# Four-layer graph network on one core: a convolution moved in the scan, other tile counts and weight loads in the second attention, x moved in and out in pieces

## The edit

It has these parts:

- scan: both halves of the second chunk's convolution are issued ahead of the loop, and the addition of a chunk's output to `x` comes one step later (9 for 8);
- second attention: three mask tiles for two, three X tiles for four, `cj` lies in the tile of `srcn`, and the weight and bias of the fusing projection are loaded from the attention's block, behind the first head's masks; `x` is read back first in the block of the projection;
- `x` comes in as four DMAs, each with a semaphore of its own, with the identity second in the queue; the wait for the last read of `x` is moved from the end of `layer3_turn` to the first addition of the last GRU stage; `x` is stored chunk by chunk in that stage, and the stage that stored it is gone.

```diff
@@ -79,6 +79,8 @@
         self.adj_even = self.sem("adj_even")
         self.adj_odd = self.sem("adj_odd")
         self.s_again = self.sem("adj_again")
+        self.s_x_in = [self.sem("x_loaded%d" % c) for c in range(NC)]
+        self.s_out = self.sem("out_stored")
         self.steps = Steps(None, self.sem("dve_steps"))
         self.rstd, self.shift = self.sb(ctx, "x_rstd", [P, NB]), self.sb(ctx, "x_shift", [P, NB])
         self.act_waits = self.sem("act_waits_carried")
@@ -216,15 +218,17 @@
 
         @block.sync
         def _(sp):
-            sp.dma_start(k.x[:, :, :], io["x"].rearrange("(b p) f -> p b f", p=P)).then_inc(s_load, 16)
-            sp.dma_start(k.ident[:, :], io["ident"]).then_inc(s_load, 16)
-            sp.wait_ge(s_load, 32)
+            for c in range(NC):
+                sp.dma_start(k.x[:, chunk_of(c), :], io["x"].rearrange("(b p) f -> p b f", p=P)[:, chunk_of(c), :]).then_inc(k.s_x_in[c], 16)
+                if c == 0:
+                    sp.dma_start(k.ident[:, :], io["ident"]).then_inc(s_load, 16)
+            sp.wait_ge(s_load, 16)
 
         @block.vector
         def _(v):
             v.memset(k.zeros[:, :], 0.0)
             v.memset(k.eps[:, :], EPS)
-            v.wait_ge(s_load, 32)
+            v.wait_ge(s_load, 16)
             v.tensor_copy(k.ident_b[:, :], k.ident[:, :]).then_inc(s_const, 1)
 
 
@@ -297,6 +301,7 @@
 
                 for c in range(NC + 3):
                     if c < NC:
+                        v.wait_ge(k.s_x_in[c], 16)
                         moments(v, k.x, st, mv, c, s_st, c, s_mv)
                     if 1 <= c <= NC:
                         v.wait_ge(s_std, c)
@@ -784,6 +789,8 @@
                     mm.then_inc(s_y, 1)
 
                 steps(0)
+                conv(1, 1, range(KC))
+                conv(1, 0, range(KC))
                 for q in range(NC):
                     more = q + 1 < NC
                     for n in range(DS):
@@ -799,13 +806,8 @@
                                 total(g - 1)
                         if n == 0 and q == 0:
                             skip(0)
-                            conv(1, 1, range(KC))
-                        if n == 1 and q == 0:
-                            conv(1, 0, (0, 1))
                         if n == 0 and q and more:
                             conv(q + 1, 0, (2, 3))
-                        if n == 2 and q == 0:
-                            conv(1, 0, (2, 3))
                         if n == 3 and more:
                             project(q + 1)
                         if n == 5 and more:
@@ -998,7 +1000,7 @@
                     scan(g)
                     if n == 1 and q:
                         gate(q - 1)
-                    if n == 8 and q:
+                    if n == 9 and q:
                         add_out(q - 1)
                     if g:
                         weigh(g - 1)
@@ -1127,12 +1129,14 @@
         of_heads = dict(zip(("edge", "inverse", "scale", "descale", "linear", "near", "far"), (per_head[:, n, :] for n in range(7))))
         pick = k.sb(ctx, "l2_pick", [P, H2], BF16)
         layer2_project(k, w, V, ad, srcn, nd_rows, of_heads, pick)
-        cj = k.sb(ctx, "l2_cj", [P, NB, H2])
+        cj = srcn
         bj = k.sb(ctx, "l2_bj", [P, NB, H2])
         layer2_maxima(k, w, ad, srcn, rows, of_heads, cj, bj)
         hout = k.sb(ctx, "l2_hout", [P, NB, D])
-        layer2_attend(k, of_heads, V, ad, rows, nd_rows, hout, pick, cj, bj)
-        layer2_fuse(k, hout)
+        fw = load_weights(k, ctx, [("L2_fuse_WT", [D, D]), ("L2_fuse_b", [P, D])])
+        s_fw = k.sem("l2_fuse_weights")
+        layer2_attend(k, of_heads, V, ad, rows, nd_rows, hout, pick, cj, bj, fw, s_fw)
+        layer2_fuse(k, hout, fw, s_fw)
 
 
 def layer2_project(k, w, V, ad, srcn, nd_rows, of_heads, pick):
@@ -1392,12 +1396,12 @@
                     pe.transpose(ro[:, ds(b * P, P)], rn[:, b, :], k.ident_b[:, :]).then_inc(s_rt, 1)
 
 
-def layer2_attend(k, of_heads, V, ad, rows, nd_rows, hout, pick, cj, bj):
+def layer2_attend(k, of_heads, V, ad, rows, nd_rows, hout, pick, cj, bj, fw, s_fw):
 
 
     with ExitStack() as ctx:
         LEAKY_ON_VECTOR = (0, 0, 1, 0, 0, 1, 0, 1)
-        PR, XR, ER, BR = 3, 4, 3, 2
+        PR, XR, ER, BR = 3, 3, 3, 3
         NU = H2 * UNITS
         ND0 = k.sb(ctx, "l2_ND", [P, N])
         ND = (ND0[:, :], k.x[:, :, :].rearrange("p b f -> p (b f)"))
@@ -1443,6 +1447,10 @@
                         sp.wait_ge(s_add, 2 * (G - BR + 1))
                         sp.wait_ge(s_bt[G % BR], 16 * (G // BR))
                     sp.dma_start(BT[:, G % BR, :], k.masks[jb]).then_inc(s_bt[G % BR], 16)
+                    if G == NB:
+                        for n in fw:
+                            sp.dma_start(fw[n][:, :], k.io[n] if len(k.io[n].shape) > 1 else k.io[n].partition_broadcast(P)).then_inc(s_fw, 16)
+                sp.wait_ge(s_fw, 16 * len(fw))
 
             @block.tensor
             def _(pe):
@@ -1585,10 +1593,10 @@
                 divide(H2 - 1)
 
 
-def layer2_fuse(k, hout):
+def layer2_fuse(k, hout, fw, s_fw):
 
     with ExitStack() as ctx:
-        w = load_weights(k, ctx, [("L2_fuse_WT", [D, D]), ("L2_fuse_b", [P, D]), ("L2_ln_g", [P, D]), ("L2_ln_b", [P, D])])
+        w = load_weights(k, ctx, [("L2_ln_g", [P, D]), ("L2_ln_b", [P, D])])
         s_w = k.sem("l2f_weights")
         hoT = k.sb(ctx, "l2_hoT", [P, N])
         y = k.sb(ctx, "l2_y", [P, NB, D])
@@ -1605,9 +1613,9 @@
 
             @block.sync
             def _(sp):
+                sp.dma_start(k.x[:, :, :], k.x_kept).then_inc(k.s_x_kept, 16)
                 for n in w:
-                    sp.dma_start(w[n][:, :], k.io[n] if len(k.io[n].shape) > 1 else k.io[n].partition_broadcast(P)).then_inc(s_w, 16)
-                sp.dma_start(k.x[:, :, :], k.x_kept).then_inc(k.s_x_kept, 16)
+                    sp.dma_start(w[n][:, :], k.io[n].partition_broadcast(P)).then_inc(s_w, 16)
                 sp.wait_ge(s_w, 16 * len(w))
                 sp.wait_ge(k.s_x_kept, 32)
 
@@ -1615,10 +1623,10 @@
             def _(pe):
                 for b in range(NB):
                     pe.transpose(tr[:, b // 4, ds(b % 4 * P, P)], hout[:, b, :], k.ident[:, :]).then_inc(s_tr, 1)
-                pe.wait_ge(s_w, 16 * len(w))
+                pe.wait_ge(s_fw, 16 * len(fw))
                 for b in range(NB):
                     pe.wait_ge(s_hoT, b // 4 + 1)
-                    pe.matmul(yp[:, b // 4, ds(b % 4 * P, P)], hoT[:, ds(b * P, P)], w["L2_fuse_WT"][:, :], start=True, stop=True).then_inc(s_y, 1)
+                    pe.matmul(yp[:, b // 4, ds(b % 4 * P, P)], hoT[:, ds(b * P, P)], fw["L2_fuse_WT"][:, :], start=True, stop=True).then_inc(s_y, 1)
 
             @block.scalar
             def _(act):
@@ -1668,7 +1676,7 @@
 
                 def biased(c):
                     v.wait_ge(s_y, 4 * c + 4)
-                    v.tensor_tensor(y[:, chunk_of(c), :], yp[:, c, :].rearrange("p (b f) -> p b f", f=D), row(w["L2_fuse_b"][:, :], 4), ALU.add).then_inc(s_yb, 1)
+                    v.tensor_tensor(y[:, chunk_of(c), :], yp[:, c, :].rearrange("p (b f) -> p b f", f=D), row(fw["L2_fuse_b"][:, :], 4), ALU.add).then_inc(s_yb, 1)
                     v.wait_ge(s_yb, c + 1)
                     moments(v, y, st, mv, c, s_st, c, s_mv)
 
@@ -1946,6 +1954,14 @@
         with k.block() as block, ExitStack() as pctx:
             gp = k.ps(pctx, tag + "gp", [P, 2, 4, CH])
 
+            @block.sync
+            def _(sp):
+                res = k.io["out"].rearrange("(b p) f -> p b f", p=P)
+                for c in range(NC):
+                    sp.wait_ge(s_add, 4 * (c + done) + 4)
+                    sp.dma_start(res[:, chunk_of(c), :], k.x[:, chunk_of(c), :]).then_inc(k.s_out, 16)
+                sp.wait_ge(k.s_out, 16 * NC)
+
             @block.tensor
             def _(pe):
                 for c in range(NC + 1):
@@ -2009,6 +2025,8 @@
 
                 def add(c):
                     v.wait_ge(s_tr, c + done + 1)
+                    if c == 0:
+                        v.wait_ge(k.s_x_stored, 32)
                     for b in range(4):
                         xb = k.x[:, 4 * c + b, :]
                         v.scalar_tensor_tensor(xb, gp[:, c % 2, 3, ds(b * P, P)], dg[:, 4 * c + b:4 * c + b + 1], xb, ALU.mult, ALU.add).then_inc(s_add, 1)
@@ -2477,7 +2495,6 @@
         def _(sp):
             sp.wait_ge(s_tr, NB)
             sp.dma_start(k.x[:, :, :], k.x_kept).then_inc(k.s_x_stored, 16)
-            sp.wait_ge(k.s_x_stored, 32)
 
         @block.tensor
         def _(pe):
@@ -2489,16 +2506,6 @@
             for c in range(NC):
                 act.wait_ge(s_tr, 4 * c + 4)
                 act.activation(esT[:, ds(c * CH, CH)], tr[:, c, :], ACT.Copy).then_inc(s_c, 1)
-
-
-def stage_store(k):
-    s_out = k.sem("out_stored")
-    with k.block() as block:
-
-        @block.sync
-        def _(sp):
```

(3 more changed lines are left out.)

## The program it belongs to

```python
h = relu(layernorm(x)); x = x + L0(h, adj)      # dense attention from x itself
h = relu(layernorm(x)); x = x + L1(h, adj)      # graph convolution, then a state-space scan
h = relu(layernorm(x)); x = x + L2(h, adj)      # 8-head graph attention
h = relu(layernorm(x)); x = x + L3(h, adj)      # 3-head signed attention with GRU cells

# L1, the scan: x is 2048 x 128, 256 inner channels, 16 states
xconv = sum(xpad[k:k+L] * conv_w[:, k] for k in range(4)) + conv_b
u = silu(xconv); dbc = u @ w_xp
dt = softplus(dbc[:, :8] @ w_dt + b_dt)
# per token: hst = exp(dt*A) * hst + dt*B*u;  y = hst @ C
y = (ys + u * D_skip) * silu(z); return y @ w_out

# L2, the second attention: 8 heads of 16
attn = a_src[:, None, :] + a_dst[None, :, :] + adj[:, :, None] * edge_W[:, 0] + edge_b
attn = softmax(leaky(where(adj > 0, attn, -inf)), axis=1)
y = einsum('ijh,jhd->ihd', attn, h).reshape(n, 128) @ fuse_W.T + fuse_b
y = relu(layernorm(y) * ln_g + ln_b)

# L3, its last step
node_output = gru_cell(edge_support, h, ...)
return de[:, None] * edge_output + dn[:, None] * node_output
```

## The kernel as it stood

| what | value |
|---|---|
| median of 3 runs | 1908.71 us (1907.74 to 1912.02) |
| profiled execution, its own time | 1913.94 us |
| its span | 1912.1 us |
| mean granted TensorE clock | 0.94 |
| busy: TensorE / VectorE / ScalarE / GpSimd | 1514.6 / 1433.3 / 1228.5 / 214.7 us |
| second attention, ScalarE: leaky x160, exponentials x160 and x96 | 193.6 + 161.3 + 114.3 us |
| second attention, VectorE: X x256, leaky x96 | 317.8 + 124.1 us |
| load of a mask tile, 512 KB: issue to landing, median | 3.3 us |
| store of 256 KB (adj_bf): issue to landing, median | 2.0 us |

### Its profile

One profiled execution on the slowest core, in us unless ns is written; L12 is line 12 of the kernel. 1 busy time (PEld: TensorE's weight loads), 2 busy tenths in 40 slices (PEclk: granted clock), 3 DMA queues, 4 the chain that ended last, 5 costly groups with the idle time before them and its releaser, 6 DMA issues. The chain is left out here.

```text
span 1912.1 us, 19907 instructions
## 1 busy us (share of the span) xinstructions
PE 1514.6 (79%) x6700; PEld 619.0 (32%) x6700; DVE 1433.3 (75%) x1659; ACT 1228.5 (64%) x1424; POOL 214.7 (11%) x112
## 2 busy tenths in 40 slices
PE   5998868776678886588888788857977679999985
PEld 3664323332232223222222222224532233434332
DVE  4335379989749999788989988966756758787863
ACT  6666656664459995599999999952128724444432
POOL 0000048867200000000000000010002000000000
PEclk9999989999989998799999999986989979999998
DMA  7205422222222220344444444423446335555531
GB/s 276 102 1 200 182 61 70 65 67 69 66 89 88 88 88 23 132 143 166 161 164 160 144 165 165 143 72 114 175 164 200 99 110 176 159 171 166 174 101 44
DMA packets 83036, 239.24 MB, mean 125 GB/s; under 512 B 10531, under 2 KB 14766, under 8 KB 79086
## 3 DMA queue, kind: packets, MB, share of 16 engines
q1 hardware_dynamic: 82934, 237.96, 37.0%
HBM read 201.03 MB, written 36.90 MB: 124 GB/s over the span
## 5 line engine op out<-in xcount | busy, mean ns | idle before, releaser
L1511 ACT ACTIVATE l_ps<-l_X,l_ad,l_per_head 128x1024 f32<-128x1024 f32 x160 | 193.6, 1210 | 20.1 <-DVE l_X L1547 4.8
L2283 PE MATMUL l_acc<-l_W,l_hW 128*128 128x512 f32 x384 | 187.7, 612 | 12.5 <-DVE l_W L2423 6.1
L2372 ACT ACTIVATE l_U<-l_ps,l_e 128x1024 f32<-128x1024 f32 x96 | 106.9, 1114 | 138.7 <-PE l_ps L2272 138.7
L1477 PE MATMUL l_acc<-l_E,l_V 128*32 128x512 f32 x1024 | 136.4, 604 | 63.5 <-ACT l_E L1520 44.2
L1304 ACT ACTIVATE l_t<-l_masked,l_ad 128x1024 bf16<-128x1024 f32 x180 | 181.1, 1258 | 0.0
L977 DVE TENSOR_TENSOR_SCAN l_hs<-l_dA,l_state,l_dBu 128x512 f32<-128x512 f32 x128 | 157.1, 1270 | 19.5 <-ACT l_dA L899 9.8
L1522 ACT ACTIVATE l_E<-l_ps 128x1024 f32<-128x1024 f32 x160 | 161.3, 1008 | 9.4 <-PE l_ps L1466 9.4
L2423 DVE TENSOR_TENSOR l_W<-l_U,adjT 128x1024 f32<-128x1024 f32 x96 | 117.5, 1224 | 62.3 <-ACT l_U L2372 61.9
L1554 DVE SCALAR_TENSOR_TENSOR l_ps<-adjT,l_per_head,l_X 128x1024 f32<-128x1024 f32 x96 | 124.1, 1292 | 48.5 <-ACT l_E L1520 43.1
L714 POOL TENSOR_TENSOR l_dBu<-adjT,l_bc 128x1024 f32<-128x1024 f32 x64 | 150.4, 2356 | 66.0 <-DVE l_hs L977 51.2
L1466 PE MATMUL l_ps<-l_BT,ident_b 128*128 128x512 bf16 x512 | 152.9, 380 | 0.0
(11 more groups left out here) (370 smaller groups left out, 2680.5 us busy)
## 6 DMA issues: line engine op xcount, KB each, us to landing
l_BT<-adj_masks SPq DMA_DIRECT2D x128, 512.0 KB, 3.3
l_mk<-l_masks SPq DMA_DIRECT2D x96, 512.0 KB, 3.6
adjT<-in_adjT SPq DMA_DIRECT2D x16, 1024.0 KB, 6.9
l_bc<-l_b_rows SPq DMA_DIRECT2D x64, 256.0 KB, 3.1
l_masks<-l_mk SPq DMA_DIRECT2D x32, 512.0 KB, 3.7
adj_bf<-l_adj_b SPq DMA_DIRECT2D x32, 256.0 KB, 2.0
adj_masks<-l_mask SPq DMA_DIRECT2D x16, 512.0 KB, 2.9
l_BT<-l_masks SPq DMA_DIRECT2D x16, 512.0 KB, 4.0
```

What stands on the lines that cost most here:

```text
L1477: mm = pe.matmul(acc[ds(c * 32, 32), :], V[:, ds((jb * H2 + h) * VW, 32)], E[:, (2 * G + c // 2) % ER, ds(c % 2 * CH, CH)], start=jb == 0, ...
L1511: act.activation(ps[:, g % PR, :, :].rearrange("p q c -> p (q c)"), X[:, g % XR, :], ACT.Prelu, bias=ad[:, jb, h:h + 1], scale=of_heads["e ...
L2283: mm = pe.matmul(acc[:, q, :], hW[:, jb, :], W[:, g % 2, ds(q * CH, CH)], start=jb == 0, stop=jb == NB - 1, skip_group_check=True)
```

## A guess before measuring

Each touched place was taken to have its own last wait, summed singly: 4.3 + 3.5 + 4.3 + 4.4 + 2.2 + 4 = 22.7 us, less 2 for new waits, gives 1888 us; 8 times in 10 between 1881 and 1897.

## Timing with the edit

Run time went down by 1.6%.

The median went from 1909.02 us (4 runs, 1907.74 to 1912.02) to 1882.22 us (4 runs, 1878.91 to 1884.15). The ratio of the runs is 0.9836, with a 95% interval of 0.9808 to 0.9864; on 1908.71 us that is 1877.4 us, 31 us less than before. The profiled execution of the kernel before (1913.94 us) took longer than each of those four runs, and that of the changed one (1878.91 us) was the shortest of its four, so the spans differ by 35.0 us, somewhat more than the ratio says.

The account below looks back on a forecast made before the run.

Parts of the forecast that it names:

- six terms: Gains: scan 4.3, second attention 3.5, projection after it 4.3, last gate stage 4.4, start 2.2, end 4 us.
- The 2 us taken off for new waits: Loop and queue: 2 us subtracted from the summed gain of 22.7 us for new waits there.
- The convolution ahead of the loop: Scan after the second chunk's convolution: VectorE's 4.36 us idle for decay factors goes, about 4.3 us gained.
- Three mask tiles: Second attention: of TensorE's 28.8 us mask waits only 9.4 us lateness reaches the exponentials; perhaps 3.5 us back.
- three X tiles: Second attention: fewer X tiles cost nothing, as VectorE's pauses (48.5 us) are for exponentials from three PSUM tiles.
- The feared loss of 32 us with the fourth X tile: Second attention: without that cushion 32 runs of eight tiles lose 1 us each, giving 1921 us; slower overall 0.04.
- The projection's weights beneath the attention: Projection after second attention: TensorE starts 4.38 us earlier without waiting for weights, all behind follows; 4.3 us gained.
- The moved wait for x: Last gate stage: ScalarE's 4.67 us wait for x moves to the first addition, ten microseconds later; 4.4 us gained.
- x in pieces: Start: identity queued behind a quarter of x, 2.2 us gained; end: smaller last store lands sooner, 4 us gained.

Follow-up runs that it names:

- the fifth: Changed kernel with the addition of a chunk's output to x back at step 8 of the scan; median 1889.80 us, ratio 0.9866 to the kernel before.

## Afterwards

### Why the forecast was right in direction and too small

The forecast was 1888 us, a gain of 20.7, with a range down to 1881. The median, 1882.22 us, lies at the low edge of the range, and the time by the ratio, 1877.4 us, a gain of 31.3, below it.

**The main cause of the miss: the addition of a chunk's output to x, one step later in the scan.** The forecast summed six terms and gave this edit none, though the diff has it. In the kernel before, VectorE waited for TensorE's output projection ahead of that addition three times, 6.5 us in total and up to 3.3 us at once. VectorE sets the scan's pace (busy 172.67 of 189 us over the later three chunks), so waits there lengthen the scan. With that one line changed and all else as before, the kernel took 0.32% less (ratio 0.9968, interval 0.9952 to 0.9983), 6.1 us, and the scan in its trace 4.8 us less. With the line put back in the changed kernel, 5.7 us of the gain went by the ratios, whose intervals overlap, and the scan took 8.4 us longer, part of it at a lower granted clock. The 6.1 us are more than half of the 10.6 by which the forecast fell short. The cue was there to read: a row of waits by VectorE on the projection, in a stage that this engine paces. The Trainium skill, page "TensorE: Matmul & The Clock Gate", in the table at its head, gives VectorE a strictly first-in first-out queue; the trace agrees, as the next step's ready product started only after the waiting addition.

**The 2 us taken off for new waits: not lost.** The scan's first three steps kept their pace within 0.1 us in the changed kernel, and TensorE waited for no mask behind the first one.

**The convolution ahead of the loop (forecast 4.3 us): right.** With it put back in the loop, the scan took 4.5 us longer, 4.2 of them at the fourth step, where VectorE had idled 4.36 us. TensorE took 9.2 us for both halves, at a granted clock of 0.77, but in time when VectorE was still making the first step sizes.

**Three mask tiles (forecast 3.5 us), three X tiles (forecast nothing): right in direction, and the size not borne out.** The forecast priced ScalarE's wait for TensorE ahead of the exponentials, and that moved only from 9.4 to 8.7 us; TensorE's waits for masks fell by 23.5 us, most of it slack. With three mask tiles seven of the eight heads take 410.6 to 410.8 us, with two 412.0 to 415.0 us whether there are three X tiles or four, so the gain is 1.2 to 4.4 us, and 1.2 in the pair of profiled executions. In the times of whole runs it does not show: with two mask tiles put back the ratio was 0.9838, against 0.9836. The feared loss of 32 us with the fourth X tile did not come: VectorE's pauses for exponentials hardly changed (48.5 us before, 46.9 after), and behind the first load it did not wait to write X.

**The projection's weights beneath the attention (forecast 4.3 us): right, and 5.3 in the trace.** TensorE now starts 0.06 us behind the turning of the heads in place of 4.38 us. In the five other kernels with this part the same stretch was 3.1 to 4.0 us shorter than before: there the turning of the heads took 3.5 to 3.7 us at a granted clock of 0.50 to 0.54, where it took 1.94 us at the full clock before and in the changed kernel. So the size is that of the forecast or a little less. The forecast had no clock in it: in the two kernels with the wait the projection's 32 matmuls took 6.65 and 5.39 us, at a granted clock of 0.55 and 0.70, and in the six without it 3.7 to 4.1 us at 0.90 to 1.00.

**The moved wait for x (forecast 4.4 us): right, with more on top.** ScalarE's wait before the last GRU fell from 4.67 to 0.32 us. The first addition, to which the wait moved, stands 15.6 us behind that point in the kernel before and not ten, so there was more room than the forecast said. Putting the wait back cost 6.2 us in the trace and 4.0 by the ratios, whose intervals overlap. The difference between 4.4 and 6.2 to 6.5 us goes with the granted clock over the stage's first 8 us: it was 0.72 to 0.77 in the three kernels with the pause, and 1.00 in four of five without; the fifth ran at 0.71, so the pause isn't shown to be the cause. The Trainium skill, page "DMA: Bandwidth & Descriptors", section "Rules for kernel authors", has this part of the change as advice: issue a DMA early, compute, wait late. The trace agrees, by the 4.4 us.

**x in pieces.** At the start 2.2 us were forecast; the identity was there 3.5 us earlier (3.96 us for 7.47), and of this 1.8 us were left at the scan, since TensorE's clock stayed low longer in the first products: its fourth group of four transposes took 1.04 us where it had taken 0.60. In the other kernels with the same start 2.6 to 4.5 us were left. At the end 4 us were forecast and 3.1 came: the last quarter lands in 2.3 us, where the whole took 5.5. No run takes the start, the end or the projection's weights back by themselves; their sizes are read from traces.

**A stretch in which no computing code differs.** From the projection to the first GRU the changed kernel took 3.7 us less, and the granted clock goes with it. Thirteen microseconds at the same place, before and after (window, length, busy time and count of TensorE, its weight loads, VectorE, ScalarE and GpSimd, granted clock, DMA share and GB/s):

```profile
1310.00:1323.00 13.00, 13.00 (x41) 9.37 (x41) 6.05 (x13) 0.00 (x0) 0.00 (x0) 0.50 0.22 81
```

```profile
1290.00:1303.00 13.00, 13.00 (x77) 7.85 (x76) 8.90 (x15) 0.00 (x0) 0.00 (x0) 0.72 0.22 82
```

A granted clock of 0.50 is 1.2 GHz throughout, the lower of the two levels; 0.72 is part of the stretch at each. TensorE had been idle for over 20 us some ten microseconds earlier in both kernels (21.7 and 23.6 us). This need not be luck: the stretch took 72.1 to 72.2 us in all six kernels with the changed projection, and 75.9 and 73.0 us in the two with the old one. So 0.8 us or more may be a further effect of the change; what in it would do that stays open. This, and the choice of the executions that were profiled, makes the 35.0 us between the spans more than the 31 us of the ratio. How much of the ratio itself is the clock's doing stays open too.

### What to carry to other kernels

Give every line of a diff its own term, the smallest too: in a stage paced by VectorE, a 0.7 us addition placed one step too early cost 6.1 us (3.3 to 9.2), because it waited for another engine with ready work behind it. Look for such places in the waits of the pacing engine, and put the instruction behind the ready work, where its input has come. Waits on an engine with slack are worth little: 23.5 us of TensorE's waits gave 1.2 to 4.4 us.

### What the runs showed of the hardware

The granted clock of TensorE differed in the same code from kernel to kernel by more than some parts of the change are worth: 0.50 against 0.72 over 13 us in layer 3's front (3.7 us of time), and 0.71 in one kernel against 1.00 in four over the first 8 us of the last GRU (2.3 us), with no pause of more than 1.0 us ahead of it in any of the five. Ahead of the projection after the second attention a pause and a lower clock went together: after 4.1 to 4.4 us of waiting for weights it was granted 0.55 and 0.70 in two kernels, without the wait 0.90 to 1.00 in six. The scan's fourth chunk shows it in single instructions; the same product of four matmuls, before and after:

```profile
451.86 3.66 PE L758 MATMUL l_yp<-l_u,l_diagD 128*128 128x512 f32 x4 [0.98 <-DVE l_sz L989]
```

```profile
442.28 1.95 PE L763 MATMUL l_yp<-l_u,l_diagD 128*128 128x512 f32 x4 [1.19 <-DVE l_sz L991]
```

The small load of the identity (64 KB) was as late as what was queued before it: its first reader started at 7.47 us when it was queued behind 1 MB of `x`, and at 3.96 us behind a quarter of that, with three more quarters behind it in the queue. From issue to landing it took 5.7 and 2.7 us.
